# A gated Mamba and mixture-of-experts layer on eight cores: first states, fillers, splits and the last down product rearranged

## The edit

More zero matmuls: six instead of four around the bias rows of dt, three ahead of them and three behind, and eight instead of seven before the norm. The copy of dtT comes ahead of the second half's decay on ScalarE, the cut of that decay behind the tail; the first history step is handed on in halves, each in a PSUM bank of its own; zn is computed behind the first history product on GpSimd. The products of D with u come behind the third states. The down split of chunk 1 moves behind the norm, the high split of chunk 4 to where the down split of chunk 2 stood, and that one behind the first kept hidden. The last chunk's down product goes into two banks, a half of the columns in each; seven chunks' sum is added first, then each half, and each half is sent by a transfer of its own.

```diff
-FILL_START, FILL_CONV, FILL_U, FILL_SOFTPLUS, FILL_DT, FILL_STEP, FILL_NORM = 8, 4, 0, 1, 1, 1, 7
+FILL_START, FILL_CONV, FILL_U, FILL_SOFTPLUS, FILL_DT, FILL_STEP, FILL_NORM = 8, 6, 0, 1, 1, 1, 8
...
+        def first_args(h):
+            return ps[:, (4, 7)[h], 0:PAIR * P]
...
+        def last(k):
+            return ps[:, (5, 1)[k], 0:P]
...
             sp.wait_ge(out_ready, 1)
-            sp.dma_start(out, ob).then_inc(out_sent, 16)
-            sp.wait_ge(out_sent, 16)
+            sp.dma_start(out[:, 0:P], ob[:, 0:P]).then_inc(out_sent, 16)
+            sp.wait_ge(out_ready, 2)
+            sp.dma_start(out[:, P:], ob[:, P:]).then_inc(out_sent, 16)
+            sp.wait_ge(out_sent, 32)
...
-            pool.wait_ge(z_rstd, 1)
-            for h in range(H):
-                nc.gpsimd.tensor_scalar(zn[:, h, :], xzs[:, h, 0:T], mv1[:, h, 0:1], rs1[:, h:h + 1], ALU.subtract,
-                                        ALU.mult).then_inc(zn_ready, 1)
-
             def leave(s):
 
-                pool.wait_ge(ET_ready, s)
                 for h in range(H):
+                    pool.wait_ge(ET_first, h + 1)
...
             leave(1)
+            pool.wait_ge(z_rstd, 1)
+            for h in range(H):
+                nc.gpsimd.tensor_scalar(zn[:, h, :], xzs[:, h, 0:T], mv1[:, h, 0:1], rs1[:, h:h + 1], ALU.subtract,
+                                        ALU.mult).then_inc(zn_ready, 1)
             leave_both(2)
...
-            full_decay(1)
             act.wait_ge(dtT_psum, 1)
             nc.scalar.activation(dtT[:, :], pdtT, ACT.Copy).then_inc(dtT_kept, 1)
-            first_own(1)
+            full_decay(1)
             act.wait_ge(tail_psum, 1)
...
+            first_own(1)
             act.wait_ge(duT_psum, 1)
...
-            hist_decay(1)
+            for h in range(H):
+                act.wait_ge(args_first, h + 1)
+                nc.scalar.activation(ET[:, 0, h, :, :].rearrange("p k d -> p (k d)"),
+                                     first_args(h), ACT.Exp).then_inc(ET_first, 1)
...
             split_high(3)
-            split_high_down(1)
...
-            split_high(4)
+            split_high_down(1)
...
             silu(1)
-            split_high_down(2)
+            split_high(4)
             for c in range(CHUNKS):
                 keep_hidden(c)
+                if c == 0:
+                    split_high_down(2)
...
-            dve.wait_ge(down_done, CHUNKS)
+            dve.wait_ge(down_done, CHUNKS - 1)
             dve.wait_ge(x2_kept, 1)
-            nc.vector.scalar_tensor_tensor(ob, O, tg[:, 1:2], x2[:, :], ALU.mult,
-                                           ALU.add).then_inc(out_ready, 1)
+            nc.vector.scalar_tensor_tensor(ob, O, tg[:, 1:2], x2[:, :], ALU.mult, ALU.add).then_inc(most_ready, 1)
+            dve.wait_ge(most_ready, 1)
+            for k in range(H):
+                half = slice(k * P, (k + 1) * P)
+                dve.wait_ge(last_done, k + 1)
+                nc.vector.scalar_tensor_tensor(ob[:, half], last(k), tg[:, 1:2], ob[:, half], ALU.mult,
+                                               ALU.add).then_inc(out_ready, 1)
...
+            keep_awake(7, FILL_CONV // 2)
             for h in range(H):
                 mm(pv(h), dtw[0:1, 2, h * P:(h + 1) * P], ones[:, :], start=True, stop=False)
-            keep_awake(7, FILL_CONV)
+            keep_awake(7, FILL_CONV - FILL_CONV // 2)
...
-                ins = exponents(1, h)
-            ins.then_inc(args_ready, 1)
+                exponents(1, h).then_inc(args_first, 1)
...
-            down(CHUNKS - 1)
+            pe.wait_ge(low_down, CHUNKS)
+            pe.wait_ge(hT_kept, CHUNKS)
+            for a in range(2):
+                if a:
+                    pe.wait_ge(hT_low, CHUNKS)
+                for k in range(H):
+                    for i, b in ((i, b) for i in range(CM) for b in range(2 - a)):
+                        ins = mm(last(k), hT[:, (CHUNKS - 1) % 2, a, i * P:(i + 1) * P],
+                                 wd_parts(CHUNKS - 1)[:, b, i, k * P:(k + 1) * P], start=(a == 0 and i == 0 and b == 0),
+                                 stop=(a == 1 and i == CM - 1))
+                    if a:
+                        ins.then_inc(last_done, 1)
```

More of the change, by code:

```diff
@@ L246, in build @@
         dA0_ready, dA0_cut, driven0, scanned0 = sem("dA0_ready"), sem("dA0_cut"), sem("driven0"), sem("scanned0")
+        args_first, ET_first = sem("args_first"), sem("ET_first")
         args_ready, ET_ready, ED_ready, S_ready = (sem("args_ready"), sem("ET_ready"), sem("ED_ready"),
@@ L269, in build @@
             sem("down_done"))
-        out_ready = sem("out_ready")
+        most_ready, last_done, out_ready = sem("most_ready"), sem("last_done"), sem("out_ready")
         block = stack.enter_context(nc.Block())
@@ L361, in leave_both @@
             def leave_both(s):
-                pool.wait_ge(ET_ready, s)
+                pool.wait_ge(ET_ready, s - 1)
                 nc.gpsimd.tensor_tensor(
@@ L483, in hist_decay @@
             def hist_decay(s):
-                act.wait_ge(args_ready, s)
+                act.wait_ge(args_ready, s - 1)
                 nc.scalar.activation(ET[:, s - 1, :, :, :].rearrange("p h k d -> p (h k d)"), args(s),
@@ L535, in split_high_down @@
                 else:
-                    act.wait_ge(args_ready, STEPS - 1)
+                    act.wait_ge(args_ready, STEPS - 2)
                 nc.scalar.activation(wd_parts(c)[:, 0, :, :], wd[:, c * CM:(c + 1) * CM, :],
@@ L900, in exponents @@
                     pe.wait_ge(duT_kept, 1)
-                elif s > 2:
-                    pe.wait_ge(ET_ready, s - 2)
+                elif s == 3:
+                    pe.wait_ge(ET_first, H)
+                elif s > 3:
+                    pe.wait_ge(ET_ready, s - 3)
                 i = PAIR * (s - 1)
-                return mm(args(s)[:, h * PAIR * P:(h + 1) * PAIR * P], tail[:, h, :],
+                return mm(first_args(h) if s == 1 else args(s)[:, h * PAIR * P:(h + 1) * PAIR * P], tail[:, h, :],
                           diagA[:, h, i:i + PAIR, :].rearrange("p k d -> p (k d)"), start=True, stop=True)
@@ L951, in _ @@
             states(2)
[L953 to L958, removed]
             for s in range(2, STEPS):
@@ L967, in _ @@
                 if s >= STEPS - 2:
-                    pe.wait_ge(ET_ready, STEPS - 1)
+                    pe.wait_ge(ET_ready, STEPS - 2)
                     keep_awake(4, 2)
@@ L972, in _ @@
                 if s == 2:
+                    states(3)
+                    mm(Y, zeros[:, :].to_broadcast([P, P]), zeros[:, :].to_broadcast([P, DI]), start=True, stop=True,
+                       skip_group_check=True)
+                    pe.wait_ge(diagD_ready, 1)
+                    for h in range(H):
+                        mm(Y[:, h * P:(h + 1) * P], u[:, h, T:L], diagD[:, h, :], start=False, stop=True,
+                           skip_group_check=True)
                     add_products(0)
@@ L980, in _ @@
                     ins.then_inc(szT_psum, 1)
-                if s + 1 < STEPS:
+                if 2 < s < STEPS - 1:
                     states(s + 1)
```

## What the kernel has to compute

```python
# x (4, 256, 256), ctx (4, 256, 128); f32
# xattn: a Mamba block on ctx, gated by z = layernorm(x)
x1 = silu(causal_conv4(ctx @ in_proj.T) + conv_b)          # 256 channels
dt_low, Bm, Cm = split(x1 @ x_proj.T, [8, 24])             # rank 8, 16 states
dt = softplus(dt_low @ dt_proj.T + dt_b); A = -exp(A_log)
state = state * exp(dt * A) + (dt * x1) * Bm               # scan over 256 steps
y = (sum_n state * Cm + D * x1) * silu(z)
x = x + tanh(g_xattn) * y
# ffn: 32 experts of 96 units, top 8 by softmax
h = layernorm(x)
w = masked_softmax_top8(h @ gate_w.T)
out = x + tanh(g_ffn) * sum_e w[e] * (silu(h @ Wg[e].T) * (h @ Wu[e].T)) @ Wd[e].T
```

## Where the time went without the edit

| what | us |
|---|---|
| time before, median of 3 runs | 78.15 (78.15 to 78.17) |
| the profiled execution's own time | 78.54 |
| its span on the slowest core | 76.8 |
| spans of the eight cores | 72.8, 75.5, 76.6, 72.9, 76.6, 73.5, 73.4, 76.8 |
| TensorE busy in the slowest core | 68.4 (89%) |
| VectorE, ScalarE, GpSimd busy | 54.8, 52.1, 57.3 |

### Profiler output for the unedited kernel

How to read it: one execution, slowest core, us unless ns; L and a number is a source line. 1 busy time by engine, 2 the same in 40 slices (tenths; PEclk the granted TensorE clock), 3 DMA queues, 4 the chain that set the end, 5 groups by cost and what they waited for, 6 DMA issues and landing times.

```text
span 76.8 us, 1345 instructions; the slowest of 8 cores (72.8 to 76.8 us)
## 1 busy us (share of the span) xinstructions
PE 68.4 (89%) x427; PEld 48.9 (64%) x427; DVE 54.8 (71%) x116; ACT 52.1 (68%) x107; POOL 57.3 (75%) x63
## 2 busy tenths in 40 slices
PE   5999899986989999999969259999999999999950
PEld 2366277956867899897735045466867768687840
DVE  1016790889958977999996378379995989985640
ACT  3318473996697995759999869556989884743400
POOL 2033994299589999564599999999699999999000
PEclk9999956999999999999999997589999999999999
DMA  0999998999999999896000000000000000000001
GB/s 2 266 152 224 304 307 288 349 320 297 319 336 343 382 326 301 320 344 260 15 0 0 0 0 0 0 0 0 0 0 0 9 0 0 0 0 0 0 0 68
DMA packets 2438, 10.62 MB, mean 138 GB/s; under 512 B 376, under 2 KB 888, under 8 KB 2176
## 3 DMA queue, kind: packets, MB, share of 16 engines
q1 hardware_dynamic: 2416, 10.52, 43.8%
q10 hardware_dynamic: 16, 0.02, 0.4%
HBM read 10.41 MB, written 0.13 MB: 137 GB/s over the span
## 4 chain that ended last, share of the span: by engine, by line
PE 68%; ACT 17%; DVE 5%; issue 3%; POOL 2%; DVEq 0%; POOLq 0%; ACTq 0%
PE ps L1036 10%; PE ps L1013 8%; PE ps L1012 8%; PE ps L904 7%; PE ps L1016 7%; ACT early L526 7%; PE ps L914 6%; PE ps L814 5%; PE ps L837 4%; PE ps L1025 3%; PE ps L822 2%; ACT dA L455 2%; PE ps L924 2%; ACT ET L486 2%; ACT dA L492 1%
## 5 line engine op out<-in xcount | busy, mean ns | idle before, releaser
L306 POOL TENSOR_TENSOR diagA<-ident,Aneg 128x256 f32<-128x256 f32 x14 | 8.2, 612 | 4.0 <-DVE Aneg L596 4.0
L814 PE MATMUL ps<-zeros 128*128 128x512 bf16 x31 | 10.2, 445 | 0.9 <-POOL zeros L295 0.9
L388 POOL TENSOR_TENSOR early<-wgu,early 128x768 f16<-128x768 f32 x6 | 9.7, 1642 | 0.8 <-ACT early L526 0.8
L364 POOL TENSOR_TENSOR ET<-ET,duT 128x512 f32<-128x512 f32 x6 | 7.6, 1270 | 2.8 <-ACT ET L486 2.8
L786 DVE SCALAR_TENSOR_TENSOR softplus<-ps,we,softplus 128x96 f32<-128x96 f32 x32 | 7.9, 306 | 2.5 <-PE ps L1016 2.5
L691 DVE TENSOR_TENSOR_SCAN X<-dA,ps 128x512 f32<-128x512 f32 x7 | 8.5, 1215 | 1.4 <-PE ps L914 1.4
L492 ACT ACTIVATE dA<-dt,Aneg 128x127 f32<-128x127 f32 x28 | 8.8, 390 | 0.0
L394 POOL TENSOR_TENSOR dA<-wd,dA 128x768 f16<-128x768 f32 x4 | 8.0, 2006 | 0.0
L394 POOL TENSOR_TENSOR diagA<-wd,diagA 128x768 f16<-128x768 f32 x4 | 8.0, 2002 | 0.0
L914 PEld LDWEIGHTS ps<-Bh,ET 128*128 128x128 f32 x56 | 6.9, 191 | 1.2 <-issue 1.0
L904 PE MATMUL ps<-diagA,tail 128*128 128x256 f32 x28 | 7.6, 393 | 0.0
(11 more groups left out here) (155 smaller groups left out, 170.4 us busy)
## 6 DMA issues: line engine op xcount, KB each, us to landing
wgu<-w_gu SPq DMA_DIRECT2D x8, 768.0 KB, 17.6
wd<-w_dn SPq DMA_DIRECT2D x2, 1536.0 KB, 19.8
pk<-first SPq DMA_DIRECT2D x1, 280.0 KB, 3.6
xzs<-xz SPq DMA_DIRECT2D x1, 256.0 KB, 3.3
pk<-later SPq DMA_DIRECT2D x1, 193.0 KB, 5.2
xrs<-xr SPq DMA_DIRECT2D x1, 128.0 KB, 15.0
out<-softplus SPq DMA_DIRECT2D x1, 128.0 KB, 1.8
ident<-eye SPq DMA_DIRECT2D x1, 64.0 KB, 3.4
```

Of the source, the lines that this page charges most:

```text
L306: nc.gpsimd.tensor_tensor(diagA[:, h, i:i + PAIR, :], ident[:, :].unsqueeze(1).to_broadcast([P, PAIR, P]), Aneg[:, h * NS + PAIR * s:h * N ...
L388: nc.gpsimd.tensor_tensor(lo.rearrange("p k c -> p (k c)"), wgu[:, c, w, :, :].rearrange("p k c -> p (k c)"), hi.rearrange("p k c -> p (k ...
L814: ins = mm(ps[:, bank, :], zeros[:, :].to_broadcast([P, P]), zeros[:, :].to_broadcast([P, 512]), start=True, stop=True, skip_group_check=True)
```

## Expected

The prediction took a serial path, from softplus through the scan and norm to the expert matmuls, and TensorE's clock as the bounds. From 78.15 us it took 1.5 without the clock and 1.7 for one recovered stretch: about 74.9, range 72.9 to 77.0.

## Measured

Change in run time: +4.0%.

The changed kernel takes 81.2 us (median of 4, 81.05 to 81.44), the kernel before 78.16 us beside it: a ratio of 1.0395, 95% interval 1.0351 to 1.044, so 3.0 us slower where 3.3 us faster had been forecast.

What follows compares the result with a forecast made beforehand.

Steps and rivals of the forecast that it cites:

- zn and the scan: First states in the scan: earlier dtT copy, halved arguments and moved zn give back perhaps 0.7 of VectorE's 0.96 us wait.
- Its sentence on the other side: Slower case, chance 0.06: a new pause costs some core the clock for 4 us, last product bound by weight loads; about 78.9.
- One stretch recovered everywhere: Start or norm: shorter pauses let all eight cores regain one of two low-clock stretches, 1.7 us; both 73.2, neither 76.7.
- the two old falls: Core 7's low-clock stretches, behind pauses ahead of the dt product and the norm's transposes, each losing about 1.7 us.
- 1.5 us without the clock: Savings apart from the clock: 0.7 at the first states, 0.6 at the norm, 0.2 at the end, together 1.5 us.
- 0.6 us at the norm: Norm: its logarithm no longer waits behind a 0.83 us down split; statistics were ready about 0.6 us before it.
- 0.2 at the end: Kernel's end: the last sum of 0.48 us becomes halves, with transfers started one by one, saving 0.2 us.
- the clock decides: Whole kernel: TensorE's clock helps set the end; slowest core 76.8 us at 0.956, one keeping the clock 72.8.
- the slowest core counts: All eight cores must profit from the regained clock, as the slowest sets the time.

## Review

### Why the prediction was wrong

- **The main cause.** It forecast 74.9 us; 81.2 came. The change thins what TensorE does around the states of steps 1 to 3, and six of eight cores lose half their clock there for a time, down to a mean of 0.70 to 0.90 between 21 and 38 us, where no core fell before. zn (the normalised rows that make the gate), 1.58 us on GpSimd, was put between the first and the second history product, so TensorE paused 0.94 to 1.13 us before the second states. With that pause filled by five matmuls of zeros, nothing else changed, the clock stayed at 1.00 there on all cores and the kernel took 78.15 us: 3.05 us come back. zn moved by itself in the kernel before gave 82.47 us beside 78.15. The pause does not fix which cores fall: two of eight had it and kept 1.00.
- **A second cause.** The products of D no longer stand between the second and the third states, whose matmuls have one column each, and the third states come ahead of the products of steps 0 and 1. This order alone, put into the kernel before, gave 79.47 us beside 78.38. With zn alone put back the changed kernel took 79.68 us, but 76.84 in the one execution of five in which no core's mean clock was as low as 0.934; with both put back it took 76.8: together 4.4 us. What it is in this order that costs the clock, with TensorE busy throughout, is open: some cores fall and some do not, one still fell with both put back, and none fell in the scan in the kernel with the pause filled, which has the new order of the D products.
- **The step that failed: zn and the scan.** The prediction saw that GpSimd would have zn ahead of the second history block and took about 0.3 us off for it, as a delay. It asked what the clock would do only where it had fallen before, at the start and at the norm. The first states did come earlier (21.05 instead of 21.86 us on core 7), the second did not (24.21 instead of 24.03), and the wait moved from VectorE to TensorE, where it costs clock. Even as a delay it was sized too small: at full clock the scan, from its first states to its last products, takes 18.97 us with the pause filled and 18.11 with zn put back, so 0.9. Its sentence on the other side named this mechanism, a new pause with the clock lost for 4 us, and gave slower a chance of 0.06: the mechanism was right, the weight was not. On the four slowest cores means of 0.80 and 0.70 over 17 us make it about 7 to 10 us at half clock. The other half of that sentence, a last product bound by weight loads, did not come: its 18 matmuls took 1.17 us, the nine before 1.15.
- **One stretch recovered everywhere: no.** The prediction took the pause ahead of each of the two old falls for its cause. At the start the 0.52 us pause ahead of the dt product was filled, and five cores fell instead of four; on core 7 that product still took 3.38 us at half clock. In the profiled executions of the five kernels with the two more matmuls of zeros 18 of 40 cores fell there, in the three without them 10 of 24: the fall does not need this pause. At the norm three cores fell instead of four, at a pause of 1.40 us instead of 1.82. With zn and D put back the pause was 1.07, about as forecast, and one core fell. But with zn alone put back it was 1.40 too, and seven fell, so the length of this pause does not decide alone.
- **1.5 us without the clock: nothing of it in this order.** With the pause filled and all else as changed, cores that kept the clock throughout (0.995 or more) took 73.1 to 73.9 us with a median of 73.4, before 72.7 to 74.0 with a median of 73.3. By stretches at full clock: the first states came earlier by about what was forecast (0.81 us on core 7), but the scan took 19.0 us instead of 18.6, with the wait for zn in it. With zn and D put back, cores that kept the clock took 72.1 to 72.5: 1.0 of the 1.5 at best.
- **Of these, 0.6 us at the norm and 0.2 at the end: 0.2, lost again behind it, and nothing.** At full clock the norm's transposes came 3.9 us behind the scan's last products instead of 4.1, so 0.2 of the forecast 0.6: the logarithm was freed from the down split, but a high split on ScalarE still held it to 0.44 us behind its statistics (46.32 against 45.88 us on core 7). From the transposes to the end it took 31.6 us instead of 30.8, most of it a wait of 0.7 us for a low split in the third chunk. VectorE's low split of chunk 2 now starts 1.3 us ahead of the end of a GpSimd split and takes 2.14 us; with the old split order it started 0.5 us ahead and took 1.29, and ended 0.81 us behind GpSimd's in both. With that order the wait was gone and the norm's pause 2.13 us, and from the scan's last products to the end it was 35.5 us either way: the new split order gained nothing. The halves at the end were to save 0.2: from the last matmul to the end it is 2.76 us instead of 2.73, as the second transfer is issued 0.39 us behind the first.
- **What was right:** the clock decides, the slowest core counts, and 18 narrower matmuls in the last product cost next to nothing. What is left of the change is faster: with both moves undone the time is 76.8 us beside 78.38.

The Trainium skill, TensorE: Matmul & The Clock Gate, section "What's actually happening", says that a gate sets TensorE's clock by how busy the engine has been recently, and that activity releases it. The trace agrees: the pause with zeros in it kept 1.00 on all eight cores, the same pause empty went with 0.70 to 0.90 on six of them.

### What to carry to other kernels

Before moving work on another engine, look at which wait of TensorE it lengthens and what TensorE has just done: a microsecond of pause cost three here through the clock that fell behind it, besides the wait itself. Where a pause can't be closed, a few matmuls of zeros in it can be worth more than a shorter chain. Count the cores that fall in each stretch, in every kernel compared: the slowest core sets the time, and a mean clock hides where it fell. Ask of a shortened wait also what stands behind it: here a pause shortened at the norm came back as a wait for a low split in the chunks.

### What the runs showed of the hardware that was not expected

- TensorE fell to the lower clock without an idle stretch over 0.3 us, while it was counted busy for all of 17 us (0.80 in that stretch, one core, the products of D moved alone). Ahead of it stood two groups of eight one-column matmuls, in the order of the kernel before, where no core fell. Neighbouring cores with the same work in the same order kept 1.00.
- Two more matmuls of zeros at the start changed nothing that can be seen there: 18 of 40 cores fell with them, 10 of 24 without.
- VectorE's low split of 768 columns took 2.14 or 1.29 us, and ended 0.81 us behind the GpSimd split that was under way in both. The Trainium skill, SBUF — State Buffer, section "SBUF: two separate sides", says that VectorE and GpSimd share a pair of ports, and that between a GpSimd instruction and a VectorE instruction with two SBUF inputs the one that starts first holds them to its end. The trace agrees in these two places, and also where VectorE's split started first: it took 1.04 us (56.30, core 6), and GpSimd's, started at 56.48, took 2.36 instead of 1.65. No run takes GpSimd's split away.
- A transfer cut into two halves of columns ended no sooner: the second was issued 0.71 us after the last matmul (76.95 - 76.24), the whole one 0.55 us after it before (74.62 - 74.07).
